# A fused ViT tower kernel: one scan from a padded selection, owners last, four one-hot buffers, a lead of six units, and routed rows combined ahead of the last two shared sums

## The chip, the cores and the metric

The kernel runs on one core of a Trainium2 chip. The metric is the device time of one execution in microseconds (us), as the median of several runs. The text names the engines as the profile does: PE is TensorE, PEld its weight loads, DVE is VectorE, ACT is ScalarE, POOL is GpSimd, SP is the queue that issues most transfers.

## The reference, cut to what matters

```
h = tok(x)                                  # patches of 64 images -> 3136 tokens x 128
h = h + s4(layernorm(h))                    # convolution over the 49 tokens of an image
t = layernorm(h).reshape(-1, 128)           # T = 3136 tokens
shared = sum over n in 0..1 of gelu(t @ sw1[n].T + sb1[n]) @ sw2[n].T  + sb2.sum(0)
probs  = softmax(t @ gate_w.T + gate_b)     # 8 experts
top_v, top_i = top_k(probs, 2)
routed = sum over a token's two experts e of  top_v[e] * (gelu(t @ rw1[e].T + rb1[e]) @ rw2[e].T + rb2[e])
out = h + shared + routed                   # hidden width 512 everywhere
```

Every token passes through both shared experts and through the two of eight experts that the gate picks for it.

## The kernel before, in words

The first 175 us make the tokens, the convolution and the second norm. What the change touches comes after that.

**Units.** The expert work is a list of 48 units in the order of the table `ORDER`. There are 16 shared units: n = 2c and 2c+1 are the two shared experts on the 392 tokens of group c (8 groups). There are 32 routed units r0 to r31: r0 to r23 have 256 slots, r24 to r31 have 128, all of one expert each. With `LEAD = 7` the list is n0 to n6, then five routed units and one shared unit in turn (n7 to n11 stand behind r4, r9, r14, r19 and r24), then r25 to r31, and last n12 to n15. Position q of the list is a turn. In turn q PE does the first product (`up`) of the unit at q+1, and then the second product (`down`) of the unit at q. ACT makes the gelu between them. The four PSUM banks of `up` are freed by the gelu of the unit before.

**The sort.** Before r0 can start, the tokens have to be sorted by expert. DVE picks each token's two experts (`choose`), PE counts them with a triangular matrix (`count_places`), DVE turns the counts into slots (`sort_places`) and makes one-hot matrices of the slot numbers in four groups (`one_hots`: Bm for the low seven bits, Am for the tile, Av for Am times the token's number). PE multiplies them (`invert`), which gives for every slot its token. DVE makes the row numbers `take` and `give` from that (`slot_tokens`), and POOL gathers rows of `yd` by them. There are two buffers for the one-hots, so groups 2 and 3 wait until PE has used groups 0 and 1. The 64 matmuls of `invert` stand in eights between the four parts of the `up` products of n5 and n6. DVE also computes which expert owns each routed unit (`owner`, `ownsum`, `ownint`), between the steps that make the slots; SP waits for `ownint` before it loads the weights of the routed units into three buffers `wb`.

**The routed stage.** For each tile of 128 slots POOL issues a gather (`xg`) and later a scatter of the result rows into `rd`. PE transposes the gathered rows, DVE copies them to `x32`, `up` and `down` follow, DVE adds a bias row into `og`. The weights of unit i may be loaded once `og` of unit i-3 is done.

**The end.** When all scatters have landed, SP loads the routed rows of each group into `rk` (four buffers). `combine(c)` on DVE adds both routed rows, each times its share `cwk`, to h and writes `osb`, which SP stores. The shared sum of a group goes from PSUM through ACT (`total`, into `acc`), a transpose on PE (`transpose_sum`) and DVE (`add_shared`, into h). Groups 0 to 3 are combined in the last two turns with 8 products of a row by a scalar each; groups 4 to 7 after both last shared sums, with ACT making half of the products into `scl` (`scale_routed`).

## Time and profile before

| | |
|---|---|
| median of 3 runs | 406.8 us (404.8 to 408.27) |
| the profiled execution's own time | 406.12 us |
| its span, first to last instruction | 404.3 us |
| mean granted TensorE clock | 0.964 |
| PE busy in the span | 351.5 us (87%) |
| DVE, ACT, POOL busy | 190.6, 192.7, 173.0 us |

A profile shows one execution. The span is the time between its first and its last instruction; the execution's own time is 1.8 us longer. In the rows, a bracket such as `[3.49 <-DMA xg<-yd,take]` says how long the engine sat idle before the instruction and what ended that; "issue" stands where the profile shows no waiting for another engine.

### The profile page before, as it was taken

What the parts mean: (1) busy time and instruction counts of PE and PEld (TensorE: products, weight loads), DVE (VectorE), ACT (ScalarE), POOL (GpSimd) and SP (SyncE); (2) the same over time, 40 slices, a digit from 0 to 9 for tenths busy, and PEclk for the clock granted to TensorE, in tenths of its full rate; (3) what the DMA queues carried; (4) which work ended last, traced back from release to release, by engine and by line L of the source; (5) the groups of instructions that cost most, each with busy time, mean ns of one, the idle gap of its engine ahead of it and who ended that gap; (6) DMA issues with size and microseconds to landing.
All of it is one profiled execution on the core that took longest, in us unless ns stands there. A gap on an engine that the chain in (4) does not pass through costs nothing.

```text
span 404.3 us, 7108 instructions
## 1 busy us (share of the span) xinstructions
PE 351.5 (87%) x2484; PEld 280.8 (69%) x2484; DVE 190.6 (47%) x615; ACT 192.7 (48%) x416; POOL 173.0 (43%) x222
## 2 busy tenths in 40 slices
PE   1799999999767997899996899999999998977970
PEld 1557677777656786257784689888998987867740
DVE  1957777878981127958953121220212211122456
ACT  1667839764847211655622134443444343444442
POOL 7051264554310402500003777777777777633000
PEclk9999999999996999699999799999999999999995
DMA  7947699200205400400300145364453546542825
GB/s 185 259 126 210 188 237 334 95 0 0 104 21 177 149 34 2 148 12 2 142 36 19 52 168 174 118 222 165 169 222 117 203 136 216 179 181 102 255 73 150
DMA packets 22300, 54.38 MB, mean 135 GB/s; under 512 B 4569, under 2 KB 10129, under 8 KB 22269
## 3 DMA queue, kind: packets, MB, share of 16 engines
q1 hardware_dynamic: 17917, 46.35, 35.2%
q0 software_dynamic: 3968, 7.41, 6.6%
q8 instruction: 17, 0.28, 0.3%
q10 hardware_dynamic: 384, 0.23, 0.3%
q14 instruction: 14, 0.11, 0.1%
HBM read 28.10 MB, written 6.93 MB: 87 GB/s over the span
## 4 chain that ended last, share of the span: by engine, by line
PE 53%; issue 20%; DVE 9%; POOL 8%; POOLq 5%; DMA 2%; ACT 2%; DVEq 1%; SPq 1%
PE bank L1587 13%; PE bank L1616 12%; PE bank L1603 9%; PE bank L1337 3%; PE bank L1567 3%; PE bank L1569 3%; PE bank L1568 3%; DVE dT L895 3%; PE bank L1556 2%; PE bank L1642 2%; POOL QT L619 2%; POOLq L601 2%; POOL rstd L597 2%; PE bank L1654 2%; DVE h L1271 1%
## 5 line engine op out<-in xcount | busy, mean ns | idle before, releaser
L667 POOL DMA_INDIRECT xg<-yd,take x56 | 54.3, 970 | 66.5 <-DVE give L1250 49.7
L829 ACT ACTIVATE gf<-bank,wb 128x256 f32<-128x256 f32 (+1 forms) x128 | 46.8, 449 | 74.5 <-PE bank L1587 74.5
L674 POOL DMA_INDIRECT rd<-og,give x56 | 55.1, 983 | 28.0 <-DVE og L1264 14.3
L1587 PE MATMUL bank<-x,wb 128*128 128x256 f32 (+1 forms) x256 | 56.9, 365 | 7.6 <-issue 7.6
L1616 PE MATMUL bank<-wb,gf 128*128 128x128 f32 x448 | 55.4, 275 | 0.4 <-DVE og L1264 0.4
L1616 PEld LDWEIGHTS bank<-wb,gf 128*128 128x128 f32 x448 | 54.3, 192 | 1.7 <-DVE og L1264 0.8
L1587 PEld LDWEIGHTS bank<-x,wb 128*128 128x128 f32 x256 | 43.7, 195 | 13.9 <-issue 9.2
L829 ACT ACTIVATE gf<-bank,vcol 128x392 f32<-128x392 f32 x64 | 32.4, 589 | 39.6 <-PE bank L1569 39.5
L1257 DVE COPY x<-bank 128x256 f32<-128x256 f32 (+1 forms) x32 | 12.5, 392 | 70.0 <-PE bank L1587 66.5
L1603 PE MATMUL bank<-gf,ws 128*128 128x392 f32 x128 | 44.9, 493 | 0.0
L1371 PE MATMUL bank<-patchT,Wp 128*128 128x392 f32 x96 | 37.3, 514 | 0.0
L1603 PEld LDWEIGHTS bank<-gf,ws 128*128 128x128 f32 x128 | 24.1, 192 | 13.8
L1264 DVE TENSOR_TENSOR og<-bank,wb 128x256 f32<-128x256 f32 (+1 forms) x32 | 12.5, 391 | 44.4 <-PE bank L1616 42.9
L1337 PE MATMUL bank<-ident,Xr 112*128 112x112 f32 x168 | 22.9, 280 | 3.8 <-ACT patchT L698 2.0
L1567 PE MATMUL bank<-yh,ws 128*128 128x392 f32 x64 | 24.7, 386 | 1.5 <-ACT gf L829 1.5
L698 ACT COPY patchT<-bank 128x448 f32<-128x448 f32 (+1 forms) x48 | 21.2, 489 | 8.5 <-PE bank L1337 8.3
L1337 PEld LDWEIGHTS bank<-ident,Xr 112*128 112x128 f32 x168 | 18.8, 151 | 9.0 <-issue 4.7
L1371 PEld LDWEIGHTS bank<-patchT,Wp 128*128 128x128 f32 x96 | 17.2, 199 | 7.4 <-issue 0.8
L713 ACT COPY Xr<-Xc 112x896 f32<-112x896 f32 x24 | 22.2, 942 | 0.0
L1569 PE MATMUL bank<-yh,ws 128*128 128x392 f32 x64 | 21.7, 340 | 0.0
L1568 PE MATMUL bank<-yl,ws 128*128 128x392 f32 x64 | 21.7, 339 | 0.0
L895 DVE RECIPROCAL dT<-dT 128x784 f32<-128x784 f32 x4 | 20.2, 5053 | 0.3
(278 smaller groups left out, 590.5 us busy)
## 6 DMA issues: line engine op xcount, KB each, us to landing
wb<-tab SPq DMA_DIRECT2D x32, 578.0 KB, 3.1
Xc<-in_x SPq DMA_DIRECT2D x11, 784.0 KB, 6.3
rk<-rd SPq DMA_DIRECT2D x8, 392.0 KB
Tt<-kpad SPq DMA_DIRECT2D x8, 300.1 KB
raw<-in_L_ffn_rw SPq DMA_DIRECT2D x1, 2048.0 KB, 10.4
out<-osb SPq DMA_DIRECT2D x8, 196.0 KB
Tt<-kpad SPq DMA_DIRECT2D x2, 600.2 KB
Tt<-kpad SPq DMA_DIRECT2D x1, 1200.5 KB
```

What stands on the lines that cost most here:

```text
L667: G.indirect_dma_start(out=xg[i % AHEAD][:, t, :], out_offset=None, in_=yd[:, :], in_offset=bass.IndirectOffsetOnAxis(ap=take[:, at:at + 1 ...
L674: G.indirect_dma_start(out=rd[:, :], out_offset=bass.IndirectOffsetOnAxis(ap=give[:, at:at + 1], axis=0), in_=og[i % OGS][:, t, :], in_off ...
L829: nc.scalar.activation(gf[q % 2][:, o, 0:width(q)], bank[o][:, 0:width(q)], ACT.Gelu, bias=bias1(n, o)).then_inc(act_done, 1)
L895: V.reciprocal(dT[:, :, :], dT[:, :, :]).then_inc(rec_ready, 1)
L1337: return TP(dst, src, ident[0:rows_, 0:rows_])
L1371: last = MM(bank[2 + half][:, 0:GT], Wp[:, t, :], patchT[:, t, :, half * HR:(half + 1) * HR], start=t == 0, stop=t == KT - 1)
L1567: MM(dst_, hi_w, hi_x, start=start, stop=False)
L1568: MM(dst_, hi_w, lo_x, start=False, stop=False)
L1569: return MM(dst_, lo_w, hi_x, start=False, stop=stop)
L1587: last = MM(bank[o][:, 0:width(q)], wb[i % WB][:, FO + o * 128:FO + (o + 1) * 128], x32[i % 2][:, 0:width(q)], start=True, stop=True)
L1603: last = MM(bank[4][:, 0:GT], ws2[:, n % NS, o * D:(o + 1) * D], gf[q % 2][:, o, :], start=begin and o == 0, stop=last_ and o == FO - 1)
L1616: last = MM(bank[7][:, D * t:D * (t + 1)], gf[q % 2][:, o, 128 * t:128 * (t + 1)], wb[i % WB][:, FO + F + o * D:FO + F + (o + 1) * D], sta ...
```

## The change

The sort: `choose` writes the selection once, with a zero column ahead of each expert's 32 entries, in bf16, and scans it straight into `cum`; the second copy `run` and the conversion are gone. `sort_places` reads the counts from PSUM. All steps of the owners stand in a function of their own, behind the one-hots. The one-hots have four buffers, so all four groups are made in turn 0, each with Am ahead of Bm; for groups 0 to 2 the product with the token numbers is made by POOL, in place, and `Av` is gone. `count_places` stands behind the first of the four parts of n2's `up`, and `invert` is one block of 64 matmuls in turn 3. The lead has six units, so n6 to n11 stand behind r4, r9, r14, r19, r24 and r29.

The end: ACT scales the rows of groups 2 to 7 in place in `rk`; groups 2 to 5 in the last turns, between the gelus. DVE combines all groups after the last turn in order, and groups 6 and 7 take their shared sum last, straight from PSUM (group 7's from bank 6 instead of bank 5).

```diff
-LEAD = 7
+LEAD = 6
-ALONE = 4
+ALONE = 2
+LATE = 6
+SCALED_AT = {NU - 4: (2, 3), NU - 3: (4,), NU - 2: (5,)}
-S_TURN = 4
+S_TURN = 3
+POOL_HOTS = (0, 1, 2)
...
+        def sum_bank(c):
+            return bank[5 if c < NG - 1 else 6]
...
+            for g in POOL_HOTS:
+                pool.wait_ge(same_ready, g + 1)
+                ids = idh[:, JG * (g % 2):JG * (g % 2 + 1)]
+                G.tensor_tensor(Am[g][:, :, :], Am[g][:, :, :], ids.unsqueeze(1).broadcast_to([PAIR, NQ, JG]), ALU.mult).then_inc(pool_hot, 1)
...
             def scale_routed(c):
                 act.wait_ge(ld_r[c % RKS], 16 * (c // RKS + 1))
-                if c >= ALONE + 2:
-                    act.wait_ge(out_ready, c - 1)
+                if c == ALONE:
+                    act.wait_ge(shares_ready, 1)
                 for g in range(GP):
                     p = GP * c + g
-                    last = nc.scalar.mul(scl[c % 2][:, g, :], rk[c % RKS][:, g, 0, :], cwk[:, 0, p:p + 1])
+                    last = nc.scalar.mul(rk[c % RKS][:, g, 0, :], rk[c % RKS][:, g, 0, :], cwk[:, 0, p:p + 1])
...
+                for c in SCALED_AT.get(q, ()):
+                    scale_routed(c)
+            for c in range(LATE, NG):
+                scale_routed(c)
             if shared_at(NU - 1):
                 total(ORDER[NU - 1] // NS)
-            for c in range(ALONE, NG):
-                scale_routed(c)
...
-                V.memset(run[:, :, 0:1], 0.0)
-                V.tensor_tensor(sel[:, :, :], one, two, ALU.add)
-                V.tensor_tensor(run[:, :, 1:NPAIR + 1], one, two, ALU.add)
-                dve.drain()
-                flat = run[:, :, :].rearrange("t e p -> t (e p)")
-                V.tensor_tensor_scan(flat, keep[:, :, :].rearrange("t e p -> t (e p)"), flat, 0.0, ALU.mult, ALU.add)
-                dve.drain()
-                V.tensor_copy(cum[:, :, :], run[:, :, :]).then_inc(sel_ready, 1)
+                V.memset(sel[:, :, 0:1], 0.0)
+                V.tensor_tensor(sel[:, :, 1:NPAIR + 1], one, two, ALU.add)
+                dve.drain()
+                V.tensor_tensor_scan(cum[:, :, :].rearrange("t e p -> t (e p)"), keep[:, :, :].rearrange("t e p -> t (e p)"),
+                                     sel[:, :, :].rearrange("t e p -> t (e p)"), 0.0, ALU.mult, ALU.add).then_inc(sel_ready, 1)
...
             def one_hots(g):
-                b, js = g % 2, slice(JG * g, JG * (g + 1))
-                if g >= 2:
-                    dve.wait_ge(inv_T, g - 1)
...
+                V.tensor_tensor(Am[g][:, :, :], rowof[:, 0:NQ, :], qh[:, js].unsqueeze(1).broadcast_to([PAIR, NQ, JG]), ALU.is_equal).then_inc(same_ready, 1)
+                if g not in POOL_HOTS:
+                    dve.drain()
+                    V.tensor_tensor(Am[g][:, :, :], Am[g][:, :, :], ids.unsqueeze(1).broadcast_to([PAIR, NQ, JG]), ALU.mult)
+                last = V.tensor_tensor(Bm[g][:, :, :], rowof[:, :, :], rh[:, js].unsqueeze(1).broadcast_to([PAIR, 128, JG]), ALU.is_equal)
+                last.then_inc(hot_ready, 1)
...
                 dve.wait_ge(scl_ready, c - ALONE + 1)
-                V.tensor_tensor(osb[c % OSB][:, :, :], h[:, GP * c:GP * (c + 1), :], scl[c % 2][:, :, :], ALU.add).then_inc(out_ready, 1)
+                part = h[:, GP * c:GP * (c + 1), :]
+                if c < LATE:
+                    V.tensor_tensor(osb[c % OSB][:, :, :], part, rk[c % RKS][:, :, 0, :], ALU.add).then_inc(out_ready, 1)
+                    return
+                V.tensor_tensor(part, part, rk[c % RKS][:, :, 0, :], ALU.add)
+                dve.drain()
+                dve.wait_ge(sum_T, c + 1)
+                dve.wait_ge(st_out[c % OSB], 16 * (c // OSB))
+                V.tensor_tensor(osb[c % OSB][:, :, :], part, sum_bank(c)[0:PAIR, :].rearrange("p (g d) -> p g d", g=GP), ALU.add).then_inc(out_ready, 1)
...
                 if q == 0:
                     sort_places()
-                    one_hots(0)
-                    one_hots(1)
+                    dve.wait_ge(st_y, 16 * NG)
+                    for g in range(NJ // JG):
+                        one_hots(g)
+                    owners()
                     low_y(3)
-                if q == S_TURN - 1:
-                    one_hots(2)
-                    one_hots(3)
...
-            def invert(g, half):
+            def invert():
+                for g in range(NJ // JG):
                     pe.wait_ge(hot_ready, g + 1)
+                    if g in POOL_HOTS:
+                        pe.wait_ge(pool_hot, POOL_HOTS.index(g) + 1)
...
-                if S_TURN <= q < S_TURN + 2:
-                    up(q + 1, lambda o: invert(2 * (q - S_TURN) + o // 2, o % 2))
+                if q == 1:
+                    up(q + 1, lambda o: count_places() if o == 0 else None)
                 elif q + 1 < NU:
                     up(q + 1)
-                if q == 1:
-                    count_places()
+                if q == S_TURN:
+                    invert()
```

How the instructions stand on three engines, before and now. A row is a line of the kernel, the operation, what it writes and reads, and its size; x is a count.

DVE at the one-hots of turn 0, before (two groups; the rows behind are the low half of a shared operand and the first shared sum):

```order
L1229 TENSOR_TENSOR Bm_181<-rowof,rh 98x2048
L1230 TENSOR_TENSOR Am_183<-rowof,qh 98x896
L1233 TENSOR_TENSOR Av_185<-Am_183,idh 98x896
L1229 TENSOR_TENSOR Bm_182<-rowof,rh 98x2048
L1230 TENSOR_TENSOR Am_184<-rowof,qh 98x896
L1233 TENSOR_TENSOR Av_186<-Am_184,idh 98x896
L1099 TENSOR_TENSOR yl<-yf,yh 128x392
L1111 TENSOR_TENSOR h<-h,bank 98x512
```

The same place now:

```order
L1241 TENSOR_TENSOR Am_177<-rowof,qh 98x896
L1245 TENSOR_TENSOR Bm_181<-rowof,rh 98x2048
L1241 TENSOR_TENSOR Am_178<-rowof,qh 98x896
L1245 TENSOR_TENSOR Bm_182<-rowof,rh 98x2048
L1241 TENSOR_TENSOR Am_179<-rowof,qh 98x896
L1245 TENSOR_TENSOR Bm_183<-rowof,rh 98x2048
L1241 TENSOR_TENSOR Am_180<-rowof,qh 98x896
L1244 TENSOR_TENSOR Am_180<-Am_180,idh 98x896
L1245 TENSOR_TENSOR Bm_184<-rowof,rh 98x2048
L1222 TENSOR_SCALAR ends_121<-bupto 98x8
```

All four groups stand in a row, three of the four products have left DVE, and the owners (from L1222 on, eight instructions) follow.

PE from n4's `up` on, now (before, the 64 matmuls of the inversion stood in eights between the parts of n5's and n6's `up`); L1579 to L1581 are the three products of a part of a shared `up`, L1615 a shared `down`:

```order
L1579 MATMUL bank<-yh,ws_82 128x392
L1580 MATMUL bank<-yl,ws_82 128x392
L1581 MATMUL bank<-yh,ws_82 128x392
L1658 MATMUL bank<-Am_177,Bm_181 128x56 x16
L1658 MATMUL bank<-Am_178,Bm_182 128x56 x16
L1658 MATMUL bank<-Am_179,Bm_183 128x56 x16
L1658 MATMUL bank<-Am_180,Bm_184 128x56 x16
L1615 MATMUL bank<-gf_176,ws_84 128x392 x4
```

The inversion is one block ahead of n3's `down`, and nothing of PE stands between its groups.

ACT in the last four turns, before (the rows with vcol are the gelus of n12 to n15):

```order
L829 ACTIVATE gf_179<-bank,vcol 128x392 x4
L829 ACTIVATE gf_180<-bank,vcol 128x392 x4
L829 ACTIVATE gf_179<-bank,vcol 128x392 x4
L835 ACTIVATE acc<-bank,sb2s 128x392
L829 ACTIVATE gf_180<-bank,vcol 128x392 x4
L835 ACTIVATE acc<-bank,sb2s 128x392
L843 ACTIVATE scl_143<-rk_203,cwk 98x128 x4
L843 ACTIVATE scl_144<-rk_204,cwk 98x128 x4
```

and now:

```order
L838 ACTIVATE gf_175<-bank,vcol 128x392 x4
L838 ACTIVATE gf_176<-bank,vcol 128x392 x4
L852 ACTIVATE rk_203<-rk_203,cwk 98x128 x4
L852 ACTIVATE rk_204<-rk_204,cwk 98x128 x4
L838 ACTIVATE gf_175<-bank,vcol 128x392 x4
L852 ACTIVATE rk_201<-rk_201,cwk 98x128 x4
L844 ACTIVATE acc<-bank,sb2s 128x392
L838 ACTIVATE gf_176<-bank,vcol 128x392 x4
L852 ACTIVATE rk_202<-rk_202,cwk 98x128 x4
L852 ACTIVATE rk_203<-rk_203,cwk 98x128 x4
L852 ACTIVATE rk_204<-rk_204,cwk 98x128 x4
L844 ACTIVATE acc<-bank,sb2s 128x392
```

The scaling of groups 2 to 5 stands between the gelus of n13 to n15, and that of groups 6 and 7 ahead of the last shared sum.

## Rows read from the trace of the kernel before

**Rows 1.** Page, part 4: shares of the chain that ended last.

```profile
PE 53%; issue 20%; DVE 9%; POOL 8%; POOLq 5%; DMA 2%; ACT 2%; DVEq 1%; SPq 1%
```

**Rows 2.** Windows: stretch, length, busy by engine (instructions), granted clock, DMA share, GB/s.

```profile
218.00:229.00 11.00, 5.48 (x16) 4.06 (x16) 1.64 (x5) 1.22 (x3) 8.29 (x9) 0.69 0.16 48
370.00:404.30 34.30, 20.60 (x90) 15.18 (x88) 17.40 (x55) 14.16 (x34) 1.16 (x2) 0.87 0.50 145
```

**Rows 3.** Timeline, PE at the start of r0: start, length, line, operation, [idle before].

```profile
215.20 2.82 PE L1603 MATMUL bank<-gf,ws 128*128 128x392 f32 x8
221.52 0.69 PE L1654 MATMUL bank<-ident,xg 128*128 128x128 f32 x2 [3.49 <-DMA xg<-yd,take]
224.23 0.69 PE L1654 MATMUL bank<-ident,xg 128*128 128x128 f32 x2 [2.03 <-DMA xg<-yd,take]
224.71 3.62 PE L1587 MATMUL bank<-x,wb 128*128 128x256 f32 x8
...
231.48 1.89 PE L1587 MATMUL bank<-x,wb 128*128 128x256 f32 x8
```

**Rows 4.** Timeline, DVE and POOL between the inversion and the first gather.

```profile
215.42 0.28 DVE L1238 COPY inv<-bank 128x112 f32<-128x112 f32 x1 [6.49 <-PE bank L1642]
217.58 1.14 POOL L667 DMA_INDIRECT xg<-yd,take  x1 [49.70 <-DVE give L1250]
```

**Rows 5.** Timeline, DVE in the sort.

```profile
185.85 0.30 DVE L1152 CAST cum<-run 98x264 bf16<-98x264 f32 x1
187.98 0.17 DVE L1170 COPY cnt<-bank 98x8 f32<-98x8 f32 x1 [0.65 <-PE bank L1634]
193.17 0.67 DVE L1204 TENSOR_REDUCE ownsum<-owner 1x32 f32<-1x512 f32 x1
197.28 1.23 DVE L1229 TENSOR_TENSOR Bm<-rowof,rh 98x2048 f16<-98x2048 f16 x1
198.42 0.62 DVE L1230 TENSOR_TENSOR Am<-rowof,qh 98x896 f16<-98x896 f16 x1
```

**Rows 6.** Timeline, PE: n3's `down`, and eight matmuls of the inversion.

```profile
197.77 2.79 PE L1603 MATMUL bank<-gf,ws 128*128 128x392 f32 x8
...
205.34 1.08 PE L1642 MATMUL bank<-Av,Bm 98*128 98x56 f16 x8
```

**Rows 7.** Timeline, DVE and POOL side by side in an earlier stage.

```profile
51.57 1.84 POOL L619 TENSOR_TENSOR QT<-dT,bT 128x784 f32<-128x784 f32 x1
...
56.01 0.17 DVE L923 TENSOR_TENSOR sp<-sp 98x16 f32<-98x16 f32 x1
...
58.62 1.52 POOL L429 TENSOR_TENSOR bT<-s,tan 128x784 f32<-128x784 f32 x1 [0.41 <-issue]
...
59.17 0.99 DVE L923 TENSOR_TENSOR sp<-sp 98x16 f32<-98x16 f32 x1
```

**Rows 8.** Timeline, PE and DVE in the short routed units; page, part 6: weight loads.

```profile
354.86 0.69 DVE L1111 TENSOR_TENSOR h<-h,bank 98x512 f32<-98x512 f32 x1 [1.04 <-PE bank L1625]
364.76 1.13 PE L1587 MATMUL bank<-x,wb 128*128 128x128 f32 x8 [1.67 <-issue]
...
wb<-tab SPq DMA_DIRECT2D x32, 578.0 KB, 3.1
```

**Rows 9.** Timeline, PE, ACT and DVE in the last 30 us.

```profile
380.09 2.79 PE L1603 MATMUL bank<-gf,ws 128*128 128x392 f32 x8
384.86 2.79 PE L1603 MATMUL bank<-gf,ws 128*128 128x392 f32 x8
...
380.28 2.02 ACT L829 ACTIVATE gf<-bank,vcol 128x392 f32<-128x392 f32 x4 [2.75 <-PE bank L1569]
395.93 1.28 ACT L843 ACTIVATE scl<-rk,cwk 98x128 f32<-98x128 f32 x4 [2.25 <-DVE osb L1282]
...
376.71 1.14 DVE L1271 SCALAR_TENSOR_TENSOR h<-rk,cwk,h 98x128 f32<-98x128 f32 x4 [6.20 <-DMA rk<-rd]
400.80 0.69 DVE L1282 TENSOR_TENSOR osb<-h,scl 98x512 f32<-98x512 f32 x1
```

More of the change, by code:

```diff
@@ L216, in tower @@
         cwk = place("cwk", [PAIR, 2, NPAIR], "y")
[L217 removed]
+        sel = place("sel", [PAIR, E, NPAIR + 1], "y", BF16)
         cum = place("cum", [PAIR, E, NPAIR + 1], "y", BF16)
[L219 removed]
         ranks = place("ranks", [PAIR, E, NPAIR], "y")
         low = place("low", [PAIR, PAIR], "y", BF16)
[L222 removed]
         blocks = place("blocks", [PAIR, 2, E], "y")
@@ L245, in tower @@
         give = place("give", [128, NQ], "y", U32)
-        scl = [place(f"scl{i}", [PAIR, GP, D], "y") for i in range(2)]
         st2 = place("st2", [PAIR, NPAIR, 6], "y")
@@ L278, in tower @@
         gf = [place(f"gf{i}", [128, FO, GT], "g") for i in range(2)]
-        Bm = [place(f"Bm{i}", [PAIR, 128, JG], "g", F16) for i in range(2)]
-        Am = [place(f"Am{i}", [PAIR, NQ, JG], "g", F16) for i in range(2)]
-        Av = [place(f"Av{i}", [PAIR, NQ, JG], "g", F16) for i in range(2)]
+        Am = [place(f"Am{i}", [PAIR, NQ, JG], "g", F16) for i in range(4)]
+        region("ygm", end["g"], 0)
+        Bm = [place(f"Bm{i}", [PAIR, 128, JG], "g", F16) for i in range(4)]
         region("ym", end["u"], 0)
         ymx = [place(f"ymx{i}", [PAIR, GP, D], "ym") for i in range(4)]
-        ym = [place(f"ymg{i}", [PAIR, GP, D], "g") for i in range(4)]
+        ym = [place(f"ymg{i}", [PAIR, GP, D], "ygm") for i in range(4)]
         ym = [(ym if c % 2 == 0 else ymx)[c // 2] for c in range(NG)]
@@ L1323, in _ @@
             for c in range(NG):
-                if AT[NS * c + NS - 1] >= NU - 2:
-                    add_shared(c)
-            if ORDER[NU - 1] >= NSH:
-                rows_out(ORDER[NU - 1] - NSH)
-            for c in range(ALONE, NG):
                 combine(c)
```

69 lines of the change are left out of this document (32 added, 37 removed).

## The prediction

> **What bounds the kernel now.** I read the chain of waits first [rows 1]: just over half of it is PE, and from the first expert unit to the last shared sum nearly every piece of it is a PE piece. So a gain has to come from three places where PE or the end waits. The table of stages shows two of them [rows 2]: between 218 and 229 us PE is busy for only 5.5 of 11 us at a granted clock of 0.69 (a mean of its two levels, 1.2 and 2.4 GHz), and the last 34.3 us hold 20.6 us of PE and 17.4 of DVE that do not cover each other. The timelines give the details.
>
> First place, the start of r0 [rows 3]: n5's `down` ends at 218.0 (215.20 + 2.82). PE then waits 3.49 and 2.03 us for gathered rows, and r0's `up` takes 3.62 us instead of the 1.89 of the next one, since the clock had fallen. It ends at 228.3; two transposes and an `up` without a wait take about 2.2 us, so 8.1 us are lost. The chain behind it: DVE gets the inverted table at 215.42, POOL issues the first gather at 217.58 [rows 4].
>
> Second place, the short routed units [rows 8]: r30's `up` waits 1.67 us for its weights.
>
> Third place, the end [rows 9]: DVE begins to combine at 376.71, when the routed rows land, stops after two groups until the shared sums are in, and makes the last `osb` from 400.80 to 401.5.
>
> **Part 1, the sort.** The scan goes straight into `cum`, so the conversion at 185.85 [rows 5] and one sum fall away, and the count stands three parts of an `up` earlier on PE. DVE, which waited 0.65 us for it, gets it about 1.4 us earlier (it first has to finish other steps that also move up by 0.9). Without the copy of the counts (0.2) and the owners' steps between (about 1.7, of which the sum alone is 0.6 up to the next instruction), the one-hots begin near 197.28 - 3.3 = 194.0.
>
> Their work on DVE is four Bm (1.14 each from start to start), four Am (0.54 each) and one product with its drain (0.7): 7.4 us [rows 5]. POOL has three products over 896 elements. No row shows POOL on f16 with two inputs; the nearest rows take 1.52 and 1.84 us for 784 f32 elements [rows 7], so 1.74 to 2.1 us. I take 1.74, since its second operand is a broadcast row as in the 1.52 us row: 5.2 us in all.
>
> Do the two run side by side? The trace answers this for another pair [rows 7]. A DVE product with both inputs in SBUF takes 0.17 us alone; the same instruction, started at 59.17 while POOL multiplies from 58.62 to 60.14, takes 0.99 and ends at 60.16, 0.02 us after POOL. It is not slowed; it stands until POOL is done. Every one-hot instruction has both inputs in SBUF, and so has POOL's product. So I add: 194.0 + 7.4 + 5.2 = 206.6 for the last one-hot, and 208.5 for the end of the inversion (16 matmuls behind it, 0.92 us for eight [rows 6]). Side by side it would be 197.8, when PE arrives [rows 6], plus 64 matmuls at that rate, 7.4: 205.2. PE thus waits about 3.3 us inside the inversion.
>
> The Trainium skill, page "SBUF — State Buffer", section "Who interferes with whom", says that a DVE instruction with two SBUF inputs and a GpSimd instruction that reads SBUF exclude each other for the whole instruction, and that whichever is issued second stands. The trace agrees for POOL first (0.99 against 0.17); no row here shows POOL as the one that stands. By the rule alone the sum is the one above; without it, it would be the first rival's. "GPSIMD Engine Reference", section "Performance versus the Vector engine", gives 4497 ns for 2048 f32 elements, an estimate of 1.97 us for 896, by which the end would come 0.7 us later.
>
> From there to r0: behind its last one-hot DVE makes the owners (about 2.3 us, an estimate from their rows before), one low half (0.5) and a shared sum (0.6), and only then, at 210.0, reads the table. Before, 2.2 us lay between that read and the first gather [rows 4] (of which 0.3 is POOL's start), and 6.9 us between the table's end at 217.3 and the transposes at 224.2 [rows 3]. So the table is ready at 211.9, r1's rows are there at 218.8, r0's `up` ends at 220.8. The lead is one unit shorter; a shared unit is 4.77 us (380.09 to 384.86 [rows 9]), so the old kernel's 228.3 compares with 223.5. That is a gain of 2.7.
>
> Two costs have no row. The owners' delay moves the first weight loads from 197 to about 210; at 3.1 us a load [rows 8] they land in time, but beside the first gathers. And PE waits in three or four pieces of 1 to 2.3 us, after which the clock may fall; before, it cost 1.73 on r0's `up` (3.62 against 1.89 [rows 3]) after 5.5 us of waiting. Each lies between nothing and 1 to 1.7 us; I take off 0.7 for both, nearer to nothing since each wait is short, and keep **2.0 us**. Bounds of part 1: -1.5 (POOL gets in only when DVE runs out of work, and the clock falls as in [rows 2]) and 7.4 (no exclusion).
>
> **Part 2, the sixth interleaved unit.** The list is the same until r29, one unit earlier; then n11 stands between r29 and r30. Its 4.8 us of PE work cover r30's load, which was late by 1.67 [rows 8]. The shared sum of group 5, which held up a short unit's bias addition by 0.6 (354.86 [rows 8]), moves behind n11, where it costs r31's `down` about 0.8. Together **1.5 us**, between 0.9 (only r30's, with the cost) and 2.3 (without it).
>
> **Part 3, the end.** Taken from the same moment at which the rows land (376.71 on the old clock), DVE no longer stops. Groups 0 and 1 take 8 products each (2.27), groups 2 to 5 four products and an addition (1.14 + 0.69 + 0.07 = 1.9), groups 6 and 7 one addition more (2.6): 4.5 + 7.6 + 5.2 = 17.3, and 0.7 for waiting on ACT at group 5, whose scaling stands behind n15's gelu. The last `osb` ends at 394.7 instead of 401.5: **6.8 us**. What hides the rest: the last shared sum is on PE near 392.6, before DVE asks for it at 394.0. ACT's scaling of groups 2 and 3 (1.2 each [rows 9]) stands ahead of n14's gelu, which began at 380.28; with rows landing at 379 and 380 (an estimate from 3.6 us for the first load and about 1.1 for each behind it) that gelu starts at 381.7. PE needs its first part at 382.4, so 0.7 us are left. If that cover is gone, PE's end moves one for one, with 1.4 us to spare before DVE feels it.
>
> **The sum**, against the profiled execution's 406.1 (span 404.3 and 1.8 around it; the median of the runs is 406.8, 0.2% more): 406.1 - 2.0 - 1.5 - 6.8 = **395.8 us**.
>
> **Rivals.**
> - *POOL and DVE do not exclude each other here* (f16, other shapes). Then PE never waits in the inversion, the table is ready at 207.2, r1's rows at 214.1, r0 ends at 216.1: a gain of 7.4, and 390.4 us. For it: only two-input f32 rows show the exclusion, on a very small DVE instruction. Against it: the end of that instruction to within 0.02 us. Chance 0.3.
> - *POOL stands until DVE has nothing left*, so that its products come behind the owners. PE then waits 5 us and more, the clock falls as before, and part 1 gains nothing or loses 1.5: 397.8 to 399.3. Then that part does not do what it says. Chance 0.1.
> - *The end is ACT's, not DVE's.* If the four loads land 3.6 us apart (the first one's time for each), group 3's rows are there at 387.5, n14's gelu starts at 388.7, and the last `osb` ends near 400.3: part 3 gives 1.2 and the time is 401.4. Against it: before, DVE went from group 0 to group 1 without waiting. Chance 0.08.
> - *Slower: POOL's product costs several times its f32 rows.* Each microsecond above 1.74 comes three times on the path, since PE waits for every product and DVE stands as well. The gain of 10.3 is used up at 5.2 us a product; slower by 1% begins at 6.5; at 7 the time is 411.6. Against it: nothing in POOL's rows of this size is above 1.84 [rows 7]. Chance 0.03.
>
> The forecast as summed has 0.49 (394 to 397.5). The range must leave out no more than 2 in 10: it reaches down over the first rival and up over the second, 389.5 to 399.5. A measurement of this kernel tells about 1% from no change. Faster by over 1% means below 402.7, which holds in all cases but the last and the worst ends of the third: 0.92; within 1% 0.05; slower 0.03.
>
> **What would show it.** DVE's one-hot instructions, or POOL's products, longer than their prices by each other's length, and PE idle inside the inversion, show the exclusion; POOL's three products at their price beside DVE's show the first rival. The first gather at about 212 (207 in the first rival), r0's `up` at about 219 at full clock, no wait ahead of r30, DVE without a gap of over 1 us from the first combined group to the last, and the last `osb` some 18 us behind the landing of the rows. I am wrong if n14's or n15's gelu waits for routed rows with PE idle behind it, or if the first weights arrive after the first rows.

## The result and the profile after

The changed kernel takes 394.5 us (median of 4 runs, 393.9 to 395.0), against 406.6 us for the kernel before in the same comparison: a ratio of 0.970, with an interval of 0.966 to 0.975. The forecast was 395.8 us, in a range of 389.5 to 399.5. The profiled execution took 394.0 us, with a span of 392.1.

Page of the kernel after, part 1 (busy time of each engine, its share of the span, instructions):

```profile
PE 354.7 (90%) x2484; PEld 282.4 (72%) x2484; DVE 192.6 (49%) x603; ACT 193.8 (49%) x424; POOL 181.7 (46%) x225
```

PE does the same number of instructions in 12 us less of span: waits went, not work. The two stretches that answer to [rows 2], as windows of the kernel after (stretch, length, busy by engine, granted clock, DMA share, GB/s):

```profile
201.00:213.00 12.00, 11.25 (x52) 8.51 (x53) 8.17 (x25) 0.59 (x1) 3.38 (x4) 0.59 0.37 145
364.16:392.10 27.94, 21.16 (x91) 15.10 (x89) 16.68 (x49) 16.19 (x42) 1.32 (x2) 1.00 0.59 178
```

PE no longer stands idle there, but works at a mean granted clock of 0.59, which lies close to the lower of its two levels (1.2 and 2.4 GHz). The end is 6.4 us shorter than the same stretch before (34.36 us from n12's first layer).

**The sort.** Timeline of the kernel after, DVE and POOL at the one-hots (start, length, line, operation, [idle before]):

```profile
191.09 0.63 DVE L1241 TENSOR_TENSOR Am<-rowof,qh 98x896 f16<-98x896 f16 x1
191.63 1.22 DVE L1245 TENSOR_TENSOR Bm<-rowof,rh 98x2048 f16<-98x2048 f16 x1
192.76 2.32 DVE L1241 TENSOR_TENSOR Am<-rowof,qh 98x896 f16<-98x896 f16 x1
195.01 1.21 DVE L1245 TENSOR_TENSOR Bm<-rowof,rh 98x2048 f16<-98x2048 f16 x1
...
202.43 1.22 DVE L1245 TENSOR_TENSOR Bm<-rowof,rh 98x2048 f16<-98x2048 f16 x1
...
207.09 0.27 DVE L1251 COPY inv<-bank 128x112 f32<-128x112 f32 x1
...
191.79 2.81 POOL L669 TENSOR_TENSOR Am<-Am,idh 98x896 f16<-98x896 f16 x1 [25.77 <-DVE Am L1241]
195.16 2.80 POOL L669 TENSOR_TENSOR Am<-Am,idh 98x896 f16<-98x896 f16 x1 [0.56 <-DVE Am L1241]
...
209.24 1.14 POOL L676 DMA_INDIRECT xg<-yd,take  x1 [7.92 <-DVE give L1263]
```

These rows fit the exclusion, seen from both sides. POOL's product is issued at 191.79 while DVE is in Bm. If it stands until Bm ends at 192.85, it then works for 1.75 us, until 194.60; no run shows this product without VectorE beside it, so 1.75 is worked out. DVE's second Am is issued at 192.76, as Bm ends, and lasts until 195.08, 2.32 us instead of 0.63: it ends 0.48 us behind POOL's product. The pattern repeats twice. So the engines take turns; neither needs to be slowed to explain the rows.

PE in the same stretch and up to r0, timeline of the kernel after:

```profile
198.11 1.93 PE L1658 MATMUL bank<-Am,Bm 98*128 98x56 f16 x16 [1.00 <-POOL Am L669]
201.47 1.96 PE L1658 MATMUL bank<-Am,Bm 98*128 98x56 f16 x16 [1.43 <-POOL Am L669]
203.71 1.98 PE L1658 MATMUL bank<-Am,Bm 98*128 98x56 f16 x16 [0.29 <-DVE Bm L1245]
205.51 5.52 PE L1615 MATMUL bank<-gf,ws 128*128 128x392 f32 x8
...
213.02 2.79 PE L1615 MATMUL bank<-gf,ws 128*128 128x392 f32 x8
215.65 0.60 PE L1639 MATMUL bank<-ident,acc 128*98 128x128 f32 x4
216.09 0.38 PE L1669 MATMUL bank<-ident,xg 128*128 128x128 f32 x2
217.46 0.41 PE L1669 MATMUL bank<-ident,xg 128*128 128x128 f32 x2 [0.99 <-DVE x L1270]
```

PE waits 2.7 us inside the inversion. n3's second layer takes 5.52 us, where the next unit's takes 2.79: that is the half clock. The gathered rows are there when PE asks for them (no wait at 216.09), and the 0.99 us behind is not for rows but for DVE's copy of r0's rows (an experiment below shows how much of it is DVE's order).

**The end.** Timeline of the kernel after, DVE and PE:

```profile
371.20 1.14 DVE L1284 SCALAR_TENSOR_TENSOR h<-rk,cwk,h 98x128 f32<-98x128 f32 x4 [6.47 <-DMA rk<-rd]
383.30 0.69 DVE L1297 TENSOR_TENSOR osb<-h,rk 98x512 f32<-98x512 f32 x1 [0.72 <-ACT rk L852]
388.60 0.69 DVE L1303 TENSOR_TENSOR osb<-h,bank 98x512 f32<-98x512 f32 x1
...
386.86 0.64 PE L1639 MATMUL bank<-ident,acc 128*98 128x128 f32 x4 [0.70 <-ACT acc L844]
```

From the landing of the rows to the end of the last `osb` it is 18.1 us (24.8 before, [rows 9]), and DVE has one gap, 0.72 us for ACT. The gap that went is this one of the kernel before, in which DVE waited for the sum of group 6:

```profile
388.13 0.69 DVE L1111 TENSOR_TENSOR h<-h,bank 98x512 f32<-98x512 f32 x1 [6.80 <-PE bank L1625]
```

**By stages.** A stage is measured from its own beginning, so that what happened earlier does not count. All in us, from one profiled execution each; "n0" is the start of its first layer, "r0" the start of the PE instruction right behind r0's first layer, "n12" the start of its first layer. Three kernels have seven units of lead besides the lead of seven itself: before, its repeat, and before with the new end. To set one of these four beside the others, take one unit (4.77) off "n0 to r0" and add it to "r0 to n12".

| kernel | start to n0 | n0 to r0 | r0 to n12 | n12 to end | median |
|---|---|---|---|---|---|
| before | 177.39 | 50.74 | 141.81 | 34.36 | 406.6 |
| before, second time | 178.63 | 50.23 | 140.91 | 34.33 | 404.9 |
| after | 174.74 | 44.69 | 144.73 | 27.94 | 394.5 |
| after, second time | 175.07 | 44.59 | 144.65 | 27.79 | 394.2 |
| products on VectorE | 177.02 | 41.71 | 145.66 | 28.41 | 394.7 |
| after with the old end | 176.08 | 43.24 | 145.52 | 34.36 | 400.5 |
| before with the new end | 176.03 | 50.29 | 141.13 | 28.35 | 398.5 |
| after, lead of seven | 176.62 | 47.58 | 141.25 | 27.95 | 395.5 |
| VectorE, rows copied first | 175.72 | 41.36 | 145.45 | 28.27 | 393.3 |
| VectorE, inversion mixed | 177.26 | 41.06 | 147.04 | 27.84 | 394.8 |
| VectorE, four weight buffers | 178.53 | 41.10 | 138.52 | 28.45 | 388.3 |
| after, four weight buffers | 179.02 | 43.51 | 140.03 | 27.84 | 391.5 |
| all together | 175.65 | 41.19 | 142.60 | 27.96 | 387.2 |

In the first pair the change gives 50.74 - 44.69 - 4.77 = 1.28 us at the start, 141.81 + 4.77 - 144.73 = 1.85 in the routed stage and 6.42 at the end: 9.55. Another 2.65 lie ahead of n0, where the two kernels have the same instructions.

One thing in the column "n0 to r0" must be known before its rows are compared. Five profiles share PE's work up to n3's second layer, and in all five the inversion ends 30.9 to 31.0 us behind n0. Yet n3's second layer, right behind it, takes 5.52 us in the changed kernel and 5.44 in its repeat, but 4.04 with the old end, 4.03 with the lead of seven and 4.19 with GpSimd's products and four weight buffers. The granted clock falls nearly 26 us behind n0 in the first two and about 23 us behind it in the others, each time while PE waits inside the inversion. In the others it is back at 1.00 some 1.5 us before that layer ends. The layer with the old end:

```profile
206.87 4.04 PE L1612 MATMUL bank<-gf,ws 128*128 128x392 f32 x8
```

So up to 1.5 us of a difference in this column can be the place of the half clock and not the edit. No run shows what sets that place.

### The profile page after: what moved, and what is told of

Its sections match the earlier page's. It is cut to its first block, busy times and chain, and to the rows that moved or that the text cites. A ratio compares the mean times of both kernels' runs of the same rounds, so it can differ in the third digit from the quotient of the medians.

```text
span 392.1 us, 7110 instructions
## 1 busy us (share of the span) xinstructions
PE 354.7 (90%) x2484; PEld 282.4 (72%) x2484; DVE 192.6 (49%) x603; ACT 193.8 (49%) x424; POOL 181.7 (46%) x225
## 4 chain that ended last, share of the span: by engine, by line
PE 44%; issue 20%; DVE 13%; POOL 8%; POOLq 5%; ACT 4%; DMA 3%; DVEq 2%; SPq 1%; ACTq 0%
PE bank L1599 13%; PE bank L1628 13%; PE bank L1615 7%; DVE dT L906 3%; PE bank L1349 2%; DVE Am L1241 2%; POOL QT L623 2%; PE bank L1568 2%; POOLq L605 2%; POOL rstd L601 2%; PE bank L1669 2%; DMA rk<-rd 2%; PE bank L1580 1%; PE bank L1579 1%; PE bank L1581 1%
## 5 line engine op out<-in xcount | busy, mean ns | idle before, releaser
L1599 PE MATMUL bank<-x,wb 128*128 128x256 f32 (+1 forms) x256 | 55.9, 358 | 5.0 <-issue 5.0
L1599 PEld LDWEIGHTS bank<-x,wb 128*128 128x128 f32 x256 | 42.9, 190 | 11.6 <-issue 6.5
L1615 PE MATMUL bank<-gf,ws 128*128 128x392 f32 x128 | 47.6, 517 | 0.6 <-ACT acc L844 0.6
L1270 DVE COPY x<-bank 128x256 f32<-128x256 f32 (+1 forms) x32 | 12.5, 391 | 64.1 <-PE bank L1599 64.1
L1615 PEld LDWEIGHTS bank<-gf,ws 128*128 128x128 f32 x128 | 25.0, 199 | 15.6 <-issue 1.9
L1277 DVE TENSOR_TENSOR og<-bank,wb 128x256 f32<-128x256 f32 (+1 forms) x32 | 12.5, 391 | 44.9 <-PE bank L1628 43.5
L1579 PE MATMUL bank<-yh,ws 128*128 128x392 f32 x64 | 24.3, 380 | 1.7 <-ACT gf L838 1.5
L1581 PE MATMUL bank<-yh,ws 128*128 128x392 f32 x64 | 21.8, 340 | 0.0
L669 POOL TENSOR_TENSOR Am<-Am,idh 98x896 f16<-98x896 f16 x3 | 8.4, 2802 | 26.9 <-DVE Am L1241 26.9
```

Of the source, the lines that this page charges most:

```text
L1579: MM(dst_, hi_w, hi_x, start=start, stop=False)
L1581: return MM(dst_, lo_w, hi_x, start=False, stop=stop)
L1599: last = MM(bank[o][:, 0:width(q)], wb[i % WB][:, FO + o * 128:FO + (o + 1) * 128], x32[i % 2][:, 0:width(q)], start=True, stop=True)
L1615: last = MM(bank[4][:, 0:GT], ws2[:, n % NS, o * D:(o + 1) * D], gf[q % 2][:, o, :], start=begin and o == 0, stop=last_ and o == FO - 1)
```

## The experiments

**All products on VectorE.** Is it really the exclusion, and are PE's waits what the clock fell for?

```diff
-POOL_HOTS = (0, 1, 2)
+POOL_HOTS = ()
```

> The changed kernel (394.5 us) with all four identity products of the one-hots on VectorE, none on GpSimd; nothing else differs. Theory one, the two engines exclude each other: VectorE's one-hots Am, 2.30 us beside GpSimd's products in the changed kernel, fall to the 0.63 of the one that ran alone; the one-hots end near 200.4 instead of 203.7 and TensorE's 2.7 us of waits inside the inversion go to 0.3 or less, worth about 2.5 us: 392. Addition to it, the waits are also what lowers the clock: n3's down, 5.5 us behind the inversion in the changed kernel, takes 2.8 to 3.5 and about 2 us more are gained: 389.5 to 391. Rival to the addition, the inversion's own matmuls lower the clock: n3's down still takes 5 or more, 391.5 to 392.5. Rival to theory one, Am is slow for a reason of its own: it stays at 2.3, VectorE has one product more in its row, and the time is 394.5 to 397.

Measured: 394.7 us (393.0 to 395.2; ratio to before 0.975, 0.965 to 0.985), not faster than the changed kernel. Every Am and every product takes 0.62 or 0.63 us; the row of four groups takes 9.6 us (193.38 to 202.94) instead of 12.5. Timeline of this kernel, PE, and two windows of it:

```profile
197.40 5.51 PE L1658 MATMUL bank<-Am,Bm 98*128 98x56 f16 x48
203.08 1.97 PE L1658 MATMUL bank<-Am,Bm 98*128 98x56 f16 x16 [0.16 <-DVE Bm L1245]
204.87 5.48 PE L1615 MATMUL bank<-gf,ws 128*128 128x392 f32 x8
```

```profile
197.00:199.00 2.00, 2.00 (x19) 1.83 (x18) 1.91 (x4) 1.40 (x3) 0.00 (x0) 1.00 0.00 0
201.00:203.00 2.00, 1.92 (x18) 1.67 (x16) 1.91 (x4) 0.00 (x0) 0.00 (x0) 0.50 0.00 0
```

The exclusion stands: without POOL's products Am is 0.62 and PE's waits go from 2.7 to 0.16 us. The addition to it falls: PE hardly waits, and the clock still drops to 0.50 in the middle of the inversion; n3's second layer takes 5.48. And the forecast of 392 fell as well. The inversion ends 2.9 us earlier behind n0 (28.03 instead of 30.95) and the start is 2.98 us shorter (44.69 to 41.71), with n3's second layer the same; the routed stage is 0.93 longer, the end 0.47 longer. From n0 on that leaves 1.6 us. In this execution it disappears beside an n0 that comes 2.3 later, and the medians do not show it either.

**The change with the old end**, and **the kernel before with the new end.** Do the parts add up?

```diff
-ALONE = 2
-LATE = 6
+ALONE = 4
...
-                    last = nc.scalar.mul(rk[c % RKS][:, g, 0, :], rk[c % RKS][:, g, 0, :], cwk[:, 0, p:p + 1])
+                    last = nc.scalar.mul(scl[c % 2][:, g, :], rk[c % RKS][:, g, 0, :], cwk[:, 0, p:p + 1])
```

(With it `combine`, `sum_bank` and the calls of both go back to what the diff of the change takes away. The second kernel applies the same lines of the change to the kernel before.)

> The changed kernel with the end as it was: rows of chunks 0 to 3 combined in the last two turns of the order, 4 and 5 behind them, scaled into two buffers, the last sum in the old bank. By the theory that the new end is worth what the profile of the changed kernel shows from n12's first layer to the end (27.94 us against 34.36), 394.5 + 6.4 = 400.9, and that stretch is 34 to 35 us long. Rival, part of the 6.4 came of something ahead of the end (rows that land earlier with six units of lead): the stretch is 30 to 33 us, 397 to 400. For the 2.65 us that the changed kernel was earlier ahead of its first changed instruction: if they go with the new start of the routed part, n0's first layer begins near 174.7 here, if with the end or by chance, near 177.4.

> The kernel before with the new end alone: rows of chunks 0 to 5 combined ahead of the last two shared sums, scaled in place, the last sum in a bank of its own; sort, one-hots and lead as before. By the theory that the two parts add up, 406.6 - 6.4 = 400.2, with 27.5 to 28.5 us from n12's first layer to the end. Rival, the end needs the lead of six units (with five, r30 waits and its rows land later): the gain is 3 to 5 us, 401.5 to 403.5. Of the 2.65 us ahead of the change: n0's first layer near 177.4 if they belong to the new start, near 174.7 if they are chance or belong to the end.

Measured: 400.5 us (400.2 to 401.0) and 398.5 us (395.4 to 401.0), ratios 0.990 (0.980 to 0.999) and 0.985 (0.971 to 1.000). From n12 to the end it is 34.36 with the old end and 28.35 with the new one, whatever the start. So the end's 6 to 6.4 us come from the end alone; neither rival holds, since that stretch differs by no more than 0.4 between the two starts. The medians alone would not tell it (the second kernel's runs lie 5.5 us apart, and its 398.5 is below the 400.2 forecast); the stages do. n0 begins at 176.08 and 176.03, between the values that the two theories on it had named, so it decides nothing.

**A lead of seven units.**

```diff
-LEAD = 6
+LEAD = 7
```

> The changed kernel with seven units of shared work ahead of the first routed unit instead of six, so one unit fewer to lay between the short routed ones. By the theory that r0 waits for nothing any more at six, a seventh unit only moves 4.77 us from the late part to the early one, and the wait that the sixth interleaved unit removed (1.85 us in the changed kernel against the one before) comes back: 394.5 + 1.9 = 396.4, 395.5 to 397.5. Rival, the half clock behind the inversion and the 0.99 us that r0 stands for VectorE are a loss at the start that another unit of wide matmuls covers: the start gets 1 to 2 us shorter net of the unit, and the time is 393.5 to 395.

Measured: 395.5 us (393.4 to 396.2; ratio 0.977, 0.966 to 0.988), where the two theories meet. Net of the unit the start is 1.9 us shorter (47.58 - 4.77 = 42.81 against 44.69) and the routed stage 1.3 longer (141.25 + 4.77 = 146.02 against 144.73). But 1.5 of the 1.9 is n3's second layer (4.03 against 5.52), which stands ahead of the added unit and cannot be its work. Against the kernel with the old end, where that layer takes 4.04, the start is only 0.4 shorter (43.24), about the 0.38 by which PE's wait for DVE falls (0.61 instead of 0.99), and the routed stage 0.5 longer (145.52). So the rival's cover of the half clock is not shown. The theory's wait does come back, at r30 in the kernel with the lead of seven:

```profile
360.26 1.13 PE L1599 MATMUL bank<-x,wb 128*128 128x128 f32 x8 [1.67 <-issue]
```

From n0 to n12 the lead of seven takes 188.8 us, and in three profiles with six units, the same sort and three weight buffers it is 188.8 to 189.4: which lead is better, these runs do not tell.

**A fourth weight buffer.** Where did the start's gain go?

```diff
-WB = 3
+WB = 4
...
+        region("w3", end["g"], 0)
+        wb.append(place(f"wb{WB - 1}", [128, RW], "w3"))
...
+                if i == WB - 1:
+                    sp_.wait_ge(inv_T, 1)
```

> The kernel with all products on VectorE (394.7 us) and a fourth buffer for the routed weights, so that a load waits for the unit four back instead of three; the first load of the fourth buffer waits for the inversion, whose one-hots lie at its place. Theory: what the earlier start of r0 gained there (2.98 us up to r0's first layer) was given back (0.93 by n12's first layer) because the weights of r3 and later wait for a buffer; all routed first layers together wait 5.8 us for weights in that kernel's profile. With a fourth buffer this wait is under 1.5 us and r3's 1.34 is gone, 390 to 391.5. Rival, behind the buffers stands GpSimd's issue of the indirect transfers (112 at about 1.27 us, 142 of the 147.4 us between r0 and n12): then waits for gathered or scattered rows take their place and it gains under 2 us, 392.7 to 394.7.

Measured: 388.3 us (387.7 to 388.5; ratio 0.957, 0.952 to 0.961), 6.4 less than with three buffers, and below the 390 to 391.5 of the theory. The groups of the page show it, routed first layers (busy, mean ns, idle before), with three buffers and with four:

```profile
L1599 PE MATMUL bank<-x,wb 128*128 128x256 f32 (+1 forms) x256 | 55.9, 358 | 5.8 <-issue 5.8
```

```profile
L1603 PE MATMUL bank<-x,wb 128*128 128x256 f32 (+1 forms) x256 | 55.4, 356 | 0.2 <-issue 0.2
```

The routed stage goes from 145.66 to 138.52. "Issue" in those rows was a wait for weights: a load could start only when the unit three back had left its buffer, and took 3.2 us. The rival (POOL's issue of transfers) falls: no wait for gathered rows appears in its place. Of this bound the prediction has only r30's 1.67 us, though the kernel before shows 7.6 us of it in the same group.

**The changed kernel with four buffers.** Does the exclusion cost anything once nothing takes it back?

> The changed kernel as it is, GpSimd's products and all, with the fourth weight buffer alone. Theory, the exclusion of the two engines costs 2.5 to 3.6 us at the start of r0 (42.96 us behind n0's first layer against 39.37 to 39.98), and reaches the end when no later wait takes it back: 390.7 to 391.9, against 388.25 with the products on VectorE and the same buffer. Rival, part of it is taken back even then: under 390.2.

Measured: 391.5 us (390.6 to 392.2; ratio 0.964, 0.956 to 0.972), 3.3 above the same kernel with the products on VectorE, as the theory had it, though not all by its mechanism. In the two profiles 2.4 us lie at the start (43.51 against 41.10). Another 1.5 lie between r0 and n12, of which 1.1 is one short unit (r29), whose weights were 1.3 us late in this execution and 0.2 in the other. The end is 0.6 shorter, and n0 comes 0.5 later. The inversion ends 2.9 us later behind n0 (30.93 against 28.01), as with three buffers; n3's second layer takes 4.19 against 4.87 and hides 0.7 of that. So giving the products to POOL costs 2.9 us at the end of the inversion and 2.4 to 3.0 at r0. With three buffers the weight waits took back a part of that, and the median showed none of it.

**Rows copied first.** Is the 0.99 us at r0 DVE's order?

```diff
+                if q == AT[NSH] - 1:
+                    keep_x(0)
                 if shared_at(q - 2) and ORDER[q - 2] % NS == NS - 1 and ORDER[q - 2] // NS < LATE:
                     add_shared(ORDER[q - 2] // NS)
                 if routed_at(q - 1):
                     rows_out(ORDER[q - 1] - NSH)
-                if q == AT[NSH] - 1:
-                    keep_x(0)
```

> The kernel with all products on VectorE (394.7 us), with VectorE's copy of r0's transposed rows ahead of its addition of the shared sum of chunk 1 instead of behind it. Theory: the 0.99 us for which TensorE stands between the transposes of r0 and r1 is this addition alone; it goes to 0.3 or less, r0's first layer starts 39.0 us behind n0's instead of 39.98, and since r3's weights wait for r0's output this moves too: 393.7 to 394.2. Rival, another thing stands behind it (r1's rows, or r0's weights): r0's first layer stays at 39.6 to 40.0 and the time at 394.7.

Measured: 393.3 us (392.7 to 394.5; ratio 0.971, 0.966 to 0.976). The wait is 0.61 instead of 0.99, and r0's first layer ends 0.35 earlier behind n0. The theory was half right: 0.38 was the order, 0.61 remains, since the transposes of r1 use the bank that the copy of r0's rows (0.42 us) must have emptied first. The median lies 1.4 below that of the products on VectorE, more than the stages explain; n0 begins 1.3 earlier in this execution.

**The inversion mixed.** What lowers the clock, and what does it cost?

```diff
+                elif q == S_TURN:
+                    up(q + 1, lambda o: invert(o // 2) if o % 2 else None)
...
-                if q == S_TURN:
-                    invert()
                 if shared_at(q):
-                    down_shared(q)
+                    down_shared(q, (lambda o: invert(2 + o // 2) if o % 2 else None) if q == S_TURN else None)
```

> The kernel with all products on VectorE (394.7 us), with the inversion's four groups of 16 narrow matmuls laid between other work: two between the parts of n4's first layer, two between the parts of n3's second, instead of all four in one piece of 7.5 us. Theory, it is that piece, not the waits in it, behind which the granted clock fell to 0.50 (from 200 to 210 us there, though TensorE waited 0.2 us only): laid between wide matmuls, as in the kernel before, the clock stays at 1.00, n3's eight and n5's first matmuls take their usual times, and r0's first layer starts 37.5 to 38.5 us behind n0's instead of 39.98 (the inversion ends later, so up to 0.9 us of waiting for rows is in it): 392.5 to 393.5. Rival, the clock falls all the same, or the later table makes r0 wait for its rows as long as the clock had cost: 39.5 to 41, and 394.5 to 396.

Measured: 394.8 us (394.0 to 397.3; ratio 0.975, 0.968 to 0.981). Window and waits of this kernel (columns of the second: who waited, for what, us in total, times, longest):

```profile
195.00:217.00 22.00, 18.98 (x119) 15.70 (x118) 14.78 (x34) 5.93 (x12) 5.64 (x6) 1.00 0.26 97
```

```profile
PE bank L1599 <- issue: 5.8, 5, 1.9
PE bank L1671 <- DMA xg<-yd,take: 3.0, 2, 2.1
```

The granted clock is 1.00 through all of it: what it had fallen with was the inversion in one piece. The kernel before, with its eights between wide matmuls, shows the same over its own inversion:

```profile
205.00:218.00 13.00, 13.00 (x75) 9.56 (x73) 5.59 (x16) 4.05 (x8) 0.42 (x1) 1.00 0.00 1
```

But in the mixed kernel PE now stands 3.0 us for gathered rows, as the rival had it, and r0's first layer is only 0.65 us nearer to n0. The half clock and the wait for rows cover one another; taking one away shows the other. Later, behind a wait of 1.9 us for r3's weights, the clock falls after all, to 0.50 from 231.8 to 235.2 us; the routed stage is 1.4 us longer than with the inversion in one piece.

**A probe of the exclusion.** Which POOL instruction makes DVE stand?

```diff
+            for g in range(2):
+                pool.wait_ge(hot_ready, g + 1)
+                G.memset(probe[:, :], 0.0)
+                pool.drain()
+            pool.wait_ge(hot_ready, 3)
+            G.tensor_copy(probe[:, :], rowof[:, 0:NQ, :].rearrange("p q j -> p (q j)"))
+            pool.drain()
```

> The kernel with all products on VectorE, and three needless GpSimd instructions on 98x896 f16 of scratch while VectorE makes its one-hots: two that only write (memset), started beside the second and the third group, and one copy that reads and writes, beside the fourth. Not a version: it asks which GpSimd instruction makes VectorE stand. Theory, by what the traces show so far any GpSimd work on SBUF and a VectorE instruction with two SBUF inputs exclude each other: the VectorE instruction next to each of the three gets longer by what is left of GpSimd's (0.62 to over 1). Rival, only a GpSimd instruction that reads SBUF does: the one-hots beside the two memsets stay at 0.62 and 1.22, those beside the copy get longer. The Trainium skill, page SBUF — State Buffer, section Who interferes with whom, has the rival's rule for VectorE instructions with two SBUF inputs.

Timeline of the probe, POOL and DVE (one run, 394.1 us):

```profile
195.09 0.84 POOL L669 MEMSET probe<- 98x896 f16 x1 [27.89 <-DVE Bm L1253]
199.88 1.26 POOL L672 COPY probe<-rowof 98x896 f16<-98x896 f16 x1 [1.55 <-DVE Bm L1253]
...
194.95 0.62 DVE L1249 TENSOR_TENSOR Am<-rowof,qh 98x896 f16<-98x896 f16 x1
195.66 0.62 DVE L1252 TENSOR_TENSOR Am<-Am,idh 98x896 f16<-98x896 f16 x1
200.44 1.18 DVE L1252 TENSOR_TENSOR Am<-Am,idh 98x896 f16<-98x896 f16 x1
```

Beside the memset, from 195.09 to 195.93, DVE's two instructions keep their 0.62, and so do the two beside the second memset (0.62 and 0.63). Beside the copy the product takes 1.18. The rival holds: of the two POOL instructions only the one that reads SBUF makes these wait. The Trainium skill, page "SBUF — State Buffer", section "Who interferes with whom", draws the line at the same place, between GpSimd instructions that read and those that only write; the probe agrees (0.62 beside the memset, 1.18 beside the copy).

**All together.**

```diff
-                    down_shared(q, (lambda o: invert(2 + o // 2) if o % 2 else None) if q == S_TURN else None)
+                    down_shared(q, (lambda o: invert(2 + o) if o < 2 else None) if q == S_TURN else None)
...
+                if q == S_TURN:
+                    slot_tokens()
+                    low_y(3)
```

(On the mixed kernel, with the four buffers and the rows copied first.)

> All that gained so far, together: every product on VectorE, a fourth weight buffer, the inversion laid between wide matmuls (two groups in n4's first layer, the other two behind the first and the second of the four steps of n3's second layer, so that it ends about 1.3 us earlier than in the mixed run), VectorE reading the table ahead of the shared sum of chunk 0 and of the fourth low half, and r0's rows copied ahead of the sum of chunk 1. Against 388.25 us with the fourth buffer alone. Theory: r0's first layer then starts by its gathered rows, with the first gather near 31.2 us behind n0's first layer (31.6 with all products on VectorE) and r0's first layer at 37.5 to 38.2 (39.37 with the fourth buffer); with no wait for weights behind it the gain arrives at the end: 386.3 to 387.3. Rival, what r0 gains is given back again on the way to n12 or at the end, as 1.4 of 3.0 us were with three buffers: 387.8 to 388.8.

Measured: 387.2 us (386.4 to 389.2; ratio 0.953, 0.946 to 0.961), the fastest here, but not told apart from the 388.3 with the fourth buffer alone. The profile bears the theory's mechanism out only in part. PE does wait for gathered rows at r1 (0.90 us). But the first gather stands at 32.0 us behind n0 (expected 31.2), r0's first layer starts at 39.5 (expected 37.5 to 38.2), and the clock fell again:

```profile
200.00:205.00 5.00, 5.00 (x34) 4.00 (x33) 3.77 (x10) 0.09 (x1) 0.00 (x0) 0.70 0.00 0
```

With fewer wide matmuls between the last groups than in the mixed kernel, half clock came back (one profile of each). This profile is of the slowest of the four runs (389.2); 4.1 us were lost in it at two short units: 1.26 in a wait for weights, 1.13 in one for DVE's output rows, the rest at half clock behind them. What the additions are worth stays open.

**Both kernels once more.**

> The changed kernel once more, unaltered, as a measure of what one run differs from the next. Theory: everything ahead of n0's first layer (174.7 us in its first profile; 175.7 to 178.5 in the kernels derived from it) is by chance of the clock there, so that it starts anywhere between 174.7 and 178.5 here, and from there on the profile repeats within 0.5 us: r0's first layer 43.0 behind it, n12's 189.4. Median 394 to 395.5. Rival, the early start belongs to this kernel: 174.5 to 175 again.

> The kernel before once more, unaltered. Its runs lie between 402 and 410.6 us, those of the kernel with only the new end between 395.4 and 401, those of kernels with the new sort mostly within 2 us. Theory: what varies is the start of r0, where TensorE stands 5.5 us for gathered rows and r0 runs at half clock: then r0's first layer, 47.3 us behind n0's in the first profile, lies at 45 to 52 here, and the rest (145.2 to n12, 34.4 to the end) repeats within 0.5. Rival, the clock of the transposes ahead of n0 varies, as in the other kernels: n0's first layer lies anywhere between 175 and 182, and 47.3 repeats within 0.5. Second rival, the stage between r0 and n12 varies by its weight waits (144.2 in the kernel with only the new end): 143 to 149.

Measured: 394.2 us (393.9 to 395.5) and 404.9 us (402.4 to 411.6, 12 runs; ratio to the same kernel's other runs 0.999, 0.995 to 1.004). The changed kernel repeats from n0 on within 0.4 us, as the theory had it. Its n0 begins at 175.07, which lies in the theory's span and only just outside the rival's, so that point stays open. The kernel before does not vary where my theory put it (50.74 and 50.23); n0 comes 1.2 later, as in the first rival, and the routed stage is 0.9 shorter.

## Why the prediction held, and where it did not

- **The one-hots and the exclusion (part 1).** As forecast, counted from an n0 that is 2.65 us earlier: they begin at 191.09 (194.0 less 2.65 is 191.35), the last ends at 203.65 (206.6 less 2.65 is 203.95), DVE reads the table at 207.09 (207.35), the first gather is at 209.24 (about 209.35). POOL's product comes to 1.75 us (1.74 taken from the 1.52 us row of [rows 7]), and PE's waits to 2.7 (3.3). The step that had no row, POOL as the one that stands, went as reckoned: 1.06 us behind Bm. The rule of the Trainium skill that the prediction cites beside it ("SBUF — State Buffer", "Who interferes with whom") agrees with both directions of the trace. The rival without exclusion (0.3) is refuted by the same rows.
- **The clock at the start (part 1): the step that failed.** The sum lets r1's rows set r0's start, with PE standing for them, and takes off 0.7 for clock and weights together, bounded by 1 to 1.7 each, since each of PE's waits is short. Both steps missed. The clock falls without the waits too (0.16 us of them with all products on VectorE): it falls inside the inversion in one piece; in the kernel before, with the inversion in eights between wide matmuls, it stayed at 1.00. The inversion itself is not slower for it (16 of its matmuls take 1.93 us at 1.00 and 1.98 at 0.50); n3's second layer behind it takes 2.7 us more, beyond the bound, and in three kernels with the same sort 1.2 to 1.4 more. And PE does not stand for rows any more: that wait vanished behind the half clock, and the mixed kernel shows it, 3.0 us, where the clock stays up. Part 1 comes to 1.28 in the first pair and 0.87 in the second, and to 2.73 in the kernel with the old end, by where the half clock lies. That the forecast 2.0 lies between these is luck, since two errors stand against each other in it. The weights, the other half of the 0.7, cost nothing: r0's first layer does not wait for them.
- **The order on DVE (part 1).** The addition of a shared sum ahead of r0's rows was not in my list: 0.38 us of the 0.99.
- **The sixth interleaved unit (part 2).** 1.85 in the first pair and 1.03 in the second, against 1.5; 0.5 to 1.3 by the lead of seven. As written, r30 does not wait any more and r31's second layer waits longer (0.98 us, 0.43 before):

```profile
363.25 1.16 PE L1628 MATMUL bank<-wb,gf 128*128 128x128 f32 x8 [0.98 <-DVE og L1277]
```

  What I left out stands beside it: other units wait for weights as well, r24 and r28 for 1.62 and 2.00 us before, and r28 still for 1.63 after.
- **The end (part 3).** 6.42 and 6.54 against 6.8, and 6.0 to 6.4 in the two kernels with one part. The 0.7 for ACT at group 5 is 0.72 in the trace. ACT waited 2.34 us for the rows of group 2, so that n14's gelu, the place of my third rival, began at 376.51, 5.3 us behind the first landing (5.0 forecast). Behind it ACT's shared sum of group 6, with the scaling of group 4 ahead of it, kept PE's next second layer waiting for 0.59 us. That is the sign by which I would be wrong, in a small measure; DVE did not feel it, as it never waited for a shared sum.
- **The sum.** The terms give 9.55 us in the first pair and 8.4 in the second, against 10.3. That the time came out below the forecast and not above it is luck, due to a stretch that nobody changed: n0 begins 2.65 and 3.56 us earlier than in the kernel before. Among the fourteen profiles (those of the table and the probe's), whose instructions up to there are the same or nearly so, n0 begins between 174.7 and 179.0. In the first pair a large part of it arises at the transposes of raw weights (groups between 115 and 175 us, before and after):

```profile
L1337 PE MATMUL bank<-ident,raw 128*128 128x128 f32 x48 | 8.5, 347 | 3.9 <-ACT ws L773 3.0 <-DVE ws L991 0.9
```

```profile
L1349 PE MATMUL bank<-ident,raw 128*128 128x128 f32 x48 | 7.7, 327 | 1.5 <-ACT ws L782 1.5
```

  The same kernel repeated within 0.3 us in one case and 1.2 in the other. Whether a kernel's own layout settles it or chance does is open; the runs do not tell.

## What to carry to other kernels

Work that is moved to a second engine is not parallel until a row shows both at work: here three products that VectorE makes in 0.62 us each cost the path 2.9 us when GpSimd makes them, because GpSimd's product reads SBUF and VectorE's one-hots beside it take both their inputs from there. A gain at the head of a pipeline can be lost behind it at a ring of buffers: 3.0 us ahead of r0 could not be seen in the median with three weight buffers, while a fourth buffer was worth 6.4. Measure by stages, each from its own beginning, when runs of one kernel differ by as much as the effect, and look inside a stage whether an instruction that the edit does not touch has changed its time.

## What the runs showed of the hardware that I had not expected

- With all products on VectorE, a stretch of 7.5 us of narrow matmuls (98 rows, 56 columns), PE busy all along but for 0.16 us, went with a granted clock of 0.50 for some 10 us, beginning inside it. The same 64 matmuls laid in groups of 16 between wide ones left it at 1.00. The narrow matmuls took as long at either clock (1.93 and 1.98 us for 16); the wide ones behind them took 5.48 us instead of 2.79.
- The exclusion of VectorE and GpSimd adds 1.06 us to POOL's product and 1.7 to VectorE's instruction in turn, and a POOL memset of the same size (0.84 us) adds nothing.
